# A new order of the small steps between the loops of a macaron block

## The edit

It changes only the order on the engines, with these exceptions: dummy matmuls at the start are placed anew and 20 more are put in at the end, and the last tile's add and store are done in two halves.

- In an FFN step ScalarE takes the copy of h, the high part of the tile two ahead, the gates' exponential, and only then normalises the tile three ahead; before, it normalised first. The down product runs five tiles behind the up product, before six. VectorE takes the gates' first stage ahead of the low part and the adds, and some moments later or earlier in the step.
- In the first bodies the fill `q1` is made ahead of the body, and outputs and their adds stand between scores.
- In the drained slots the outputs stand ahead of the up products, and ScalarE normalises a tile further ahead.

```diff
 # TensorE, FFN step
+                if i >= 5 and i % HT == 1:
+                    if s and i == 5:
+                        pe.wait_ge(y_added, all_y(s - 1))
+                    ffn_up(f, u, 0, 6)
+                    turn_h(f // HT - 1)
+                    ffn_up(f, u, 6, KD)
+                else:
+                    ffn_up(f, u)
+                if i + 2 < NF[s]:
+                    turn_ffn(s, i + 2)
...
-                if i >= 6 and not (s and i == 6):
-                    ffn_down(f - 6)
+                if i >= 5:
+                    ffn_down(f - 5)
 # TensorE, drained slot
+                for j in range(4):
+                    out_(2, j)
+                for i in range(2, 5):
+                    up(i)
+                    turn_ffn(s, i + 2)
 # TensorE, end
+            pe.wait_ge(hwt_lo, (F0[2] + NF[2]) // HT - 1)
+            pe.wait_ge(h_read, F0[2] + NF[2])
+            keep_clock(12, bt)
+            rest_of_ffn(2, 0)
+            keep_clock(8, ps[:, 2, :])
+            for j in range(1, 5):
                 rest_of_ffn(2, j)
 # ScalarE, FFN step
+                c = (F0[s] + i) // HT
+                if i >= 5 and i % HT == 1:
+                    turned_h(c - 1)
+                keep_h(F0[s] + i)
+                if i + 2 < NF[s]:
+                    turned_ffn(s, i + 2)
+                if i % HT == 3:
+                    gates(c)
+                if i == 0:
+                    split_bm(s)
                 if i + 3 < NF[s]:
                     norm_ffn(s, i + 3)
-                keep_h(F0[s] + i)
 # VectorE, FFN step
+                if i >= 5 and i % HT == 1:
                     turned_h(c - 1)
+                for n in mom_at(s, i, True):
                     mom_ffn(s, n)
                 if i >= HT and i % HT == 0:
                     gates(c - 1, 1)
+                    gates(c - 1, 2)
+                if i % HT == 3:
+                    gates(c, 0)
                 if i + 2 < NF[s]:
                     turned_x(U0[s] + i + 2)
+                if i >= 5 and not (s == 2 and i == NF[s] - 1):
+                    ffn_add(s, i - 5)
...
+                for n in mom_at(s, i, False):
+                    mom_ffn(s, n)
 # VectorE, last tile of the last phase
+                if s == 2 and i == NF[s] - 1:
+                    dve.wait_ge(half_done, 1)
+                    xs = xacc[:, target(s, i), 0:HALF]
+                    nc.vector.tensor_tensor(xs, bout(F0[s] + i)[:, 0], xs, ALU.add).then_inc(half_added, 1)
 # the fills of the first body and those ahead of it
-        FIRST = [["q1", "pe1", "q2", "w0", "q3", "m0", "m1", "m2", "m3", "pe0", "q0", "w1"]] \
-            + [["q1", "pe1", "q2", "q3", "pe0", "q0"]] * (NPAIR - 1)
+        FIRST = [["pe1", "q2", "w0", "q3", "m0", "m1", "m2", "m3", "pe0", "q0", "w1"]] \
+            + [["pe1", "q2", "q3", "pe0", "q0"]] * (NPAIR - 1)
-        BEFORE = [["pe0", "w0", "w1", "q0"]] + [["pe0", "q0"]] * (NPAIR - 1)
+        BEFORE = [["pe0", "w0", "w1", "q0", "q1"]] + [["pe0", "q0", "q1"]] * (NPAIR - 1)
```

More of the change, by code:

```diff
@@ L257, in build_macaron @@
         ffn_added = sem("ffn_added")
+        half_done = sem("half_done")
+        half_added = sem("half_added")
         stored = [sem(f"stored{t}") for t in range(NT)]
@@ L305, in lat_at, with mom_at @@
                 return []
-            at = [{1: (0, 1), 2: (2,), 3: (3,), 5: (4, 5), 6: (6, 7)},
+            at = [{1: (0,), 2: (1,), 3: (2,), 4: (3,), 5: (4, 5), 6: (6, 7)},
                   {5: (0,), 6: (1,), 7: (2,), 9: (3,), 10: (4,), 11: (5,), 13: (6,), 14: (7,)}][s]
             return [s * KD + k for k in at.get(i, ())]
[L310 to L317, removed]
+        def mom_at(s, i, early):
+            if s == 0:
+                return [i + 4] if not early and i + 4 < NF[0] else []
+            if s == 1 and early:
+                return {5: [NT], 9: [NT + 4]}.get(i, [])
+            return {5: [NT + 1], 6: [NT + 2], 7: [NT + 3], 9: [NT + 5], 10: [NT + 6], 11: [NT + 7]}.get(i, []) \
+                if s == 1 else []
         def slot_n(p, g, k):
@@ L366, in qbase @@
         def qbase(p, g):
-            return sum(EV[:p]) * NG + EV[p] * g + len(BEFORE[p])
+            first = isinstance(g, int) and g == 0
+            return sum(EV[:p]) * NG + EV[p] * g + len(BEFORE[p]) - (not first)
         def qbase_d(p, g):
-            return sum(EVD[:p]) * NG + EVD[p] * g + len(BEFORE[p]) - 1
+            first = isinstance(g, int) and g == 0
+            return sum(EVD[:p]) * NG + EVD[p] * g + len(BEFORE[p]) - 1 - (not first)
         def q_slot(p, g, k, first, last):
-            if k:
+            if first and k < 2:
+                a, d = PRO[p][f"q{k}"]
+            elif k:
                 a, d = q_events(p, last, first)[f"q{k}"]
-            elif first:
-                a, d = PRO[p]["q0"]
             else:
@@ L625, in _ @@
             load_bm()
-            for t in range(NT):
+            for t in range(NT - 1):
                 store(2, t)
-            for t in range(NT):
+            sp.wait_ge(half_added, 1)
+            sp.dma_start(outt[2 * NT - 1, :, 0:HALF], xacc[:, target(2, NT - 1), 0:HALF]).then_inc(stored[NT - 1], 16)
+            sp.wait_ge(ffn_added, F0[2] + NT)
+            sp.dma_start(outt[2 * NT - 1, :, HALF:D], xacc[:, target(2, NT - 1), HALF:D]).then_inc(stored[NT - 1], 16)
+            for t in range(NT - 1):
                 sp.wait_ge(stored[t], 32)
+            sp.wait_ge(stored[NT - 1], 48)
         @block.tensor
@@ L689, in ffn_down @@
                     last = products(bout(f)[:, n, :], three(hT[0], hT[1], w_bm[:, 0, s], w_bm[:, 1, s]))
+                    if f == F0[2] + NF[2] - 1 and n == 0:
+                        last.then_inc(half_done, 1)
                 last.then_inc(ffn_done, 1)
@@ L771, in lat_step @@
                 latents(n, u, 6, KD)
+                if j == NT - 2 and p == 0:
+                    fill(p, 0, "w1", PRO[p])
                 if j < 5:
@@ L796, in fills, with outputs @@
                             fill(p, 0, name, ev)
+                def outputs(*js):
+                    for j in js:
+                        output(p, 0, 3, j, True, False)
                 latents(n, u, 0, 2)
-                if p == 0:
-                    fill(p, 0, "w1", PRO[p])
+                fill(p, 0, "q0", PRO[p])
                 latents(n, u, 2, 6)
-                fill(p, 0, "q0", PRO[p])
+                fill(p, 0, "q1", PRO[p])
                 latents(n, u, 6, KD)
@@ L822, in first_body @@
                 fills("pe1")
+                score(1, 2)
+                turn(0, 2)
                 score(1, 3)
                 turn(0, 3)
+                fills("q2")
                 values(slot_n(p, 0, 0), 0, True)
-                fills("q2")
                 turn(1, 0)
                 turn(1, 1)
+                fills("w0")
                 turn(1, 2)
-                fills("w0")
                 turn(1, 3)
@@ L833, in first_body @@
                 values(slot_n(p, 0, 1), 1, False)
-                fills("m0", "m1")
+                fills("m0")
+                if p > 0:
+                    outputs(0, 1, 2, 3)
                 score(2, 0)
+                fills("m1")
                 score(2, 1)
+                if p == 0:
+                    outputs(0)
                 fills("m2")
                 score(2, 2)
+                if p == 0:
+                    outputs(1)
                 fills("m3")
@@ L841, in first_body @@
                 fills("pe0")
-                for j in range(4):
-                    output(p, 0, 3, j, True, False)
+                if p == 0:
+                    outputs(2)
                 score(3, 0)
+                turn(2, 0)
                 score(3, 1)
-                turn(2, 0)
                 turn(2, 1)
+                if p == 0:
+                    outputs(3)
                 score(3, 2)
@@ L1031, in drained @@
                 out_(1, 0)
+                out_(1, 1)
                 pe.wait_ge(ra_hi, s + 1)
@@ L1060, in lat_steps, with keep_clock @@
                     lat_step(s, j)
-            def keep_clock(count):
+            def keep_clock(count, bank):
                 for _ in range(count):
-                    nc.tensor.matmul(bt[:, 0:P], ident[:, :], ident[:, :], start=True, stop=True)
+                    nc.tensor.matmul(bank[:, 0:P], ident[:, :], ident[:, :], start=True, stop=True)
             pe.wait_ge(ident_in, 16)
-            keep_clock(24)
+            keep_clock(24, bt)
             turn_ffn(0, 0)
+            keep_clock(8, bt)
             turn_ffn(0, 1)
-            keep_clock(8)
+            keep_clock(4, bt)
             pe.wait_ge(ra_hi, 1)
@@ L1202, in ffn_step @@
                     norm_lat(s, 1)
[L1203 to L1206, removed]
+                if s == 1 and i == 5:
+                    act.wait_ge(y_done, all_y(0))
                 for n in lat_at(s, i):
                     lat_weights(n)
-                if i % HT == 3:
-                    gates((F0[s] + i) // HT)
```

(106 more changed lines are left out.)

91 lines of the change are left out of this document (22 added, 69 removed).

## What the kernel has to compute

```python
# FFN: a router over 8 experts, the two largest gates, rank-16 experts
logits = flat @ router_w.T + router_b
probs = softmax(logits); topv, topi = top_k(probs, 2); gates = topv / topv.sum(-1)
h = einsum('nd,erd->ner', flat, A)
out = einsum('ner,eor->no', h * w[:, :, None], Bm) * 0.5
# attention: 32 heads, low-rank q (384) and kv (128), 64 rotated features
q = rms_norm(x @ wq_a.T) @ wq_b.T
kv_c, k_pe = split(x @ wkv_a.T); kv_up = rms_norm(kv_c) @ wkv_b.T
scores = (q_nope . k_nope + rope(q_pe) . rope(k_pe)) / sqrt(192), causal
out = softmax(scores) @ v @ wo.T
# the block
x = x + 0.5 * ffn(layernorm(x)); x = x + attn(layernorm(x)); x = x + 0.5 * ffn(layernorm(x))
```

## Baseline

| | before |
|---|---|
| time, median of 3 runs | 2415.97 us |
| the profiled execution: its time, its span | 2411.3 us, 2409.2 us |
| mean granted TensorE clock | 0.985 |
| TensorE busy (matmul) | 2323.1 us, 96% |
| VectorE busy | 1625.9 us, 67% |
| ScalarE busy | 947.6 us, 39% |
| GpSimd busy | 523.9 us, 22% |
| chain that ended last: TensorE, VectorE, ScalarE | 89%, 5%, 3% |

### One profiled run, no edit

The page is one execution under the profiler, slowest core; times in us unless marked ns, Lnnn a source line. Parts: engine busy times, 40 slices in busy tenths (PEclk is TensorE's granted clock), DMA queues, the critical chain, the costliest instruction groups (busy, mean ns, idle before and its releaser), DMA issues.

```text
span 2409.2 us, 40695 instructions
## 1 busy us (share of the span) xinstructions
PE 2323.1 (96%) x12784; PEld 1993.4 (83%) x12784; DVE 1625.9 (67%) x3580; ACT 947.6 (39%) x2311; POOL 523.9 (22%) x568
## 2 busy tenths in 40 slices
PE   7989999999999999999978989999999999999997
PEld 7977888888888888888777968888888888888886
DVE  5756666676666666766666566666666666666675
ACT  4543434343344334433344433333333333333342
POOL 3222221112222211122122322222222222222211
PEclk8999999999999999999989999999999999999999
DMA  4023333332232333333222122222222222222221
GB/s 148 13 72 107 106 102 100 106 101 86 84 102 75 97 101 106 101 106 94 94 72 80 56 53 78 77 77 79 79 78 77 77 77 77 77 77 77 74 62 70
DMA packets 100906, 203.45 MB, mean 84 GB/s; under 512 B 12528, under 2 KB 40688, under 8 KB 98800
## 3 DMA queue, kind: packets, MB, share of 16 engines
q1 hardware_dynamic: 79344, 156.55, 21.7%
q10 hardware_dynamic: 21504, 46.14, 5.9%
HBM read 97.78 MB, written 54.53 MB: 63 GB/s over the span
## 4 chain that ended last, share of the span: by engine, by line
PE 89%; DVE 5%; ACT 3%; issue 1%; POOL 1%; DMA 1%; ACTq 0%; SPq 0%; DVEq 0%
PE ps L636 74%; PE ps L932 6%; PE ps L702 4%; PE ps L891 2%; PE ps L650 1%; ACT arena L1091 1%; DVE arena L1462 1%; PE ps L897 1%; DVE stats L1471 1%; DVE xacc L1555 1%; ACT stage L1105 1%; ACT stage L1351 0%; POOL mom L1901 0%; DVE negmax L1747 0%; DMA kept_out<-arena 0%
## 5 line engine op out<-in xcount | busy, mean ns | idle before, releaser
L636 PE MATMUL ps<-arena 128*128 128x512 f32 (+1 forms) x4032 | 978.5, 384 | 21.8 <-ACT stage L1091 17.3
L1462 DVE TENSOR_TENSOR arena<-ps,arena 128x384 fp32r<-128x384 f32 (+4 forms) x920 | 549.1, 601 | 538.9 <-ACT arena L1091 533.0
L636 PEld LDWEIGHTS ps<-arena 128*128 128x128 f32 x4032 | 685.8, 194 | 144.0 <-issue 28.6
L1091 ACT ACTIVATE arena<-ps 128x384 fp32r<-128x384 f32 (+4 forms) x920 | 469.5, 526 | 851.0 <-PE ps L636 466.8
L636 PE MATMUL ps<-zT,arena 128*128 128x512 f32 x1728 | 446.7, 403 | 1.3 <-DVE arena L1462 0.8
L1351 ACT ACTIVATE stage<-ps,negmax 128x128 f32<-128x128 f32 (+3 forms) x512 | 270.7, 529 | 364.5 <-DVE negmax L1747 360.7
L1768 DVE TENSOR_TENSOR xacc<-ps,xacc 128x512 f32<-128x512 f32 x512 | 351.8, 687 | 82.5 <-PE ps L636 73.9
L636 PEld LDWEIGHTS ps<-zT,arena 128*128 128x128 f32 x1728 | 315.9, 189 | 70.9 <-ACT arena L1091 1.9
L1964 POOL TENSOR_TENSOR stage<-stage,pos_tab 128x512 f32<-128x512 f32 x64 | 82.6, 1291 | 1293.5 <-ACT stage L1091 1286.4
L636 PE MATMUL ps<-keyT,arena 128*128 128x128 f32 (+3 forms) x1536 | 349.7, 336 | 7.9 <-ACT arena L1091 4.5
L636 PEld LDWEIGHTS ps<-keyT,arena 128*128 128x128 f32 x1536 | 259.4, 190 | 64.7 <-issue 15.3
(11 more groups left out here) (84 smaller groups left out, 1298.1 us busy)
## 6 DMA issues: line engine op xcount, KB each, us to landing
arena<-arena SPq DMA_DIRECT2D x256, 128.0 KB, 2.4
kept_out<-arena SPq DMA_DIRECT2D x16, 2048.0 KB, 6.3
arena<-kept_out ACTq DMA_DIRECT2D x32, 1024.0 KB, 5.7
stage<-stage SPq DMA_DIRECT2D x256, 64.0 KB, 2.0
stage<-in_wo SPq DMA_DIRECT2D x16, 1024.0 KB, 6.0
kept_q<-arena SPq DMA_DIRECT2D x16, 768.0 KB, 7.5
arena<-kept_q ACTq DMA_DIRECT2D x32, 384.0 KB, 3.2
out<-xacc SPq DMA_DIRECT2D x16, 512.0 KB, 2.6
```

Source lines behind the costliest of these rows:

```text
L636: last = nc.tensor.matmul(dst, w, m, start=start and n == 0, stop=stop and n == len(passes) - 1, skip_group_check=skip)
L1091: return nc.scalar.activation(dst, src, ACT.Copy)
L1462: return nc.vector.tensor_tensor(dst, src, part.bitcast(F32), ALU.subtract)
```

## Forecast, written ahead of the run

TensorE, busy 96% of the span, was taken to bound nearly the whole kernel. Gains at the end, drained slots with middle FFN, first bodies and start summed to 11 to 22 us, 16 expected: 2400 us, range 2384 to 2412.

## Timing with the edit

Change in run time: -1.4%.

The change makes the kernel faster: 2382.55 us, the median of 4 runs (2381.63 to 2384.05), against 2415.16 us for the kernel before (2413.41 to 2421.73) on the same chip. The ratio is 0.9861 with a 95% interval of 0.9841 to 0.988. The two profiled executions are 28.4 us apart (spans 2409.2 and 2380.7 us).

The account below looks back on a forecast made before the run.

Parts of the forecast that it names:

- normalising one tile ahead and moving moments ahead of splits: In the two drained slots and the middle FFN: a shorter serial chain, 3 to 8 us together.
- some 90 us: Idle TensorE time in all stretches where it starves, of which a new order can take only a part.
- The start: At the kernel's start, where TensorE starves: a gain of 1 to 3 us, estimated less firmly.
- The first bodies: In the two first bodies: q1 already made and outputs spread between scores give 2 to 5 us.
- The end: At the kernel's end, the surest term: gates first, dummy matmuls and the halved last add save 5 to 6 us.
- The gates without the adds in their way: At the end: with gates first, both adds leave the chain from the last h, about 3 us.
- the dummy matmuls: At the end: they speed the four last down products (7.61 us), giving back up to 2 us.
- The last add in halves: At the end: the last add (1.23 us) in halves, one half's store ahead, saves about 0.7 us.
- The way to a slower time: In-order VectorE sits in waits, two to three us in each of six places: about 2425 us; slower 0.06.

## Looking back

### Why the prediction was too small

**The main cause.** The kernel before ran much of its middle FFN phase as a serial loop. ScalarE, which takes its instructions in order, normalised the tile three ahead before it copied h and made the high part of the tile two ahead. It stood 32.7 us before normalisations in that phase, and everything that it held up (h, on which TensorE waited 8.9 us; the high part, then VectorE's low part, add and next moments) was what the next normalisation needed. Seven adds of that phase, from 1236 to 1289 us, lie 7.7 to 10.7 us apart before, while TensorE's work of a step is about 5.0 us (4.06 us of products and 0.89 us of transposes, in the chain of the kernel before). In the changed kernel the first eight lie 5.0 to 5.7 us apart, except twice 10.9 and 10.8 us, where the gates of four tiles stand between. Moving the normalisation behind the copy and the high part in the kernel before, and nothing else, made it 18 us faster by the medians (2400.61 against 2419.03 us; ratio 0.9941), 10.7 us of it in the middle FFN of the traces; undoing that move alone in the changed kernel cost 24 us (2406.25 against 2382.55 us) and gave back 13.1 of the 14.2 us that the middle FFN had won.

**The step that failed** was the term "normalising one tile ahead and moving moments ahead of splits" for the two drained slots and the middle FFN, put at 3 to 8 us together. They gave 26.8 us (5.5, 14.2 and 7.1). The forecast named a shorter serial chain, but not the link that closed it: in the middle FFN both kernels normalise three tiles ahead, and what counted was that ScalarE's normalisation no longer stands ahead of the copy of h and the high part. That move was part of the change and had no term of its own. Nor were the 3 to 8 us worked out from rows; beside them stood only the idle shares of 10 us windows and "some 90 us" of idle TensorE time in such stretches, which is more than TensorE's idle time in the whole kernel before (2409.2 - 2323.1 = 86.1 us). The length of one round of the chain against TensorE's work in it was not compared, though the chain of the kernel before shows both.

**The drained slots** were a second loss with causes of their own. In the kernel before most of the first slot's 5.5 us lies ahead of its first up product (32.7 us, 28.4 after): the last probabilities' high part stood on ScalarE behind a split of weights that waits for a DMA, and TensorE waited 4.8 us for it. With only ScalarE's order put back there the changed kernel took 2390.2 us, with 4.7 us of that same wait; the place of the normalisation itself, between the up products, made no difference. With only TensorE's and VectorE's order put back it took 2394.32 us: 6.5 and 6.9 us more between the first and sixth up products, since moments stood behind low parts and adds. With all put back it took 2404.26 us. These last two runs overstate what the old order cost in the kernel before, where the stretch between those up products is only 1.2 and 1.8 us longer than after. And 3.5 of the 7.1 us of the second slot lie behind the sixth up product, in the last FFN's last three tiles (17.3 us, 13.8 after); what gave them was not parted.

**The start** was put at 1 to 3 us and gave 5.9. ScalarE's move alone in the kernel before gave 2.5 of them (64.4 us instead of 67.0, against 61.0 in the changed kernel). With the move undone in the changed kernel the first FFN took 70.9 us, but with less waiting than in the changed kernel and a granted clock of 0.73 instead of 0.93 (0.84 in the kernel before); so that loss came as clock, and the rest of the 5.9 us was not parted.

**The first bodies** were forecast to give 2 to 5 us, and here the sign was wrong: with their latents they cost about 5 us, 5.9 of them in pair 2. This hid part of the gains that were put too low. Two things are shown for pair 2, from its first scores to the loop: 57.1 us before, 61.7 after. One is the order: the four outputs had moved ahead of the fill for the next head's rotated queries. That fill's rotation and its transfers take 14.7 us to the last landing, which the loop's first scores wait for, and the outputs no longer cover it. With the four outputs put back behind the fill the kernel took 2378.56 us, 4.0 us less, and the stretch 57.7 us at nearly the same granted clock (0.90, against 0.89); the wait for the DMA (1.8 us) was gone. The other is the clock: it was 0.97 there before, and a run with the new order of the first body that had 0.97 there too took 58.2 us. So either the old order or the old clock takes back most of what this stretch lost, and the two do not add up; why the clock fell there stays open.

**The end** was sized rightly: 5 to 6 us forecast, 5.0 measured. The gates without the adds in their way gave 3.0 us (5.5 instead of 8.5 us from the last up product to the transposes of h), the dummy matmuls 1.9 us (the last four down products in 5.76 instead of 7.61 us, while the granted clock behind the last up product rose from 0.82 to 1.00; no run leaves the dummies out). The last add in halves, counted at 0.7, gave nothing: from the last matmul to the end it is 4.36 us before and 4.34 after. VectorE is still adding the tile before when the first half is ready, so both halves run back to back.

**The way to a slower time**, VectorE sitting in waits for late tiles, occurs, but small: its moments wait 4.2 us in all for reloaded tiles in the first drained slot and middle FFN together, where the prediction had set two to three us at each of six places. (Its 2425 us is such a sum, 12 to 18 us, only if of all the gains the end's alone is kept.)

The Trainium skill (Perfetto Trace Analysis, Optimization Strategy) says that the same gap repeating on the engine that should be saturated can mean that there is not enough SBUF or PSUM for the next tile. Here TensorE waited for the copy of h again and again (8.9 us in 6 waits), and with only the order of three instructions changed in the kernel before, and no buffer, that wait fell to 0.5 us; so this case shows a different reason for the same sign.

### What to carry to other kernels

Where several engines share a software pipeline, put on each engine first what others already wait for, and last what prepares a tile further ahead; an instruction that prepares the future and has to wait holds up everything behind it, and if its input depends on what it holds up, the pipeline becomes a serial loop. To size such a fault, take one round of the chain of waits, compare it with the bottleneck engine's work in a round, and multiply by the rounds, rather than going by the idle share of a window. Here that makes an estimate of 20 us (six rounds of 8.3 us, as the one from 1262.28 to 1270.62 us in the kernel before, against 5.0 us of work); 14.2 us were won in that phase, where TensorE now waits 8.9 us for the gates' weighted h. And when work is moved ahead into a stretch that waits, look at what it covered in the place that it left.

### What was not expected of the hardware

The kernel before varies far more from run to run than the kernel after, and its time goes with TensorE's granted clock: of 25 runs on one chip the fastest took 2406.8 us at a mean clock of 0.986, the slowest 2426.28 us at 0.976. The kernel after lay within 2.4 us in its 4 runs, at 0.989 to 0.990. By the mean clocks of the two profiled runs, (1 - 0.985) x 2409.2 = 36 us of full clock were missing before and (1 - 0.989) x 2380.7 = 26 us after, so some 10 us of the 28.4 us between these two traces reached TensorE as clock. In the middle FFN, by the same sum, 11.5 us were missing before and 6.7 after, while TensorE's waits fell from 19.3 to 11.6 us; the two together make 12.5 of the 14.2 us won there.

The granted clock is at one of two levels at any time in these traces, full (2.4 GHz) or half (1.2 GHz), and in the kernel before it is at half after a long wait of TensorE: after the wait of 4.76 us in the first drained slot, the window from 1180 to 1190 us shows 0.72. The Trainium skill (TensorE: Matmul & The Clock Gate, What's actually happening) says that a gate passes half or all of the pulses by how busy TensorE has been recently; the trace agrees. So a wait that TensorE makes can be paid twice, once as the wait and once in what runs after it.
